# Local transformer: the floor under the sums of squares as a tensor_reduce over pairs

**Profiler page.** The page is one execution under the profiler, slowest core; times in us unless marked ns, Lnnn a source line. Parts: engine busy times, 40 slices in busy tenths (PEclk is TensorE's granted clock), DMA queues, the critical chain, the costliest instruction groups (busy, mean ns, idle before and its releaser), DMA issues.

```text
span 761.1 us, 19757 instructions; the slowest of 8 cores (741.1 to 761.1 us)
## 1 busy us (share of the span) xinstructions
PE 671.3 (88%) x8224; PEld 436.2 (57%) x8224; DVE 495.3 (65%) x1072; ACT 377.4 (50%) x714; POOL 211.2 (28%) x196
## 2 busy tenths in 40 slices
PE   6988887999979987997878999999999899999975
PEld 4334453778854643443335666666666666666663
DVE  4454445455655456563657878888888888887843
ACT  4544333534423241334335666666666666666643
POOL 3101111000010031000345445445445544544410
PEclk8877777789999997898989999999999999999999
DMA  8960000000000000000001212322232322311110
GB/s 259 324 219 1 0 1 0 2 1 1 1 1 1 0 2 1 1 1 1 1 22 29 61 51 58 86 75 50 80 82 62 84 69 68 85 47 26 30 31 11
DMA packets 12760, 36.59 MB, mean 48 GB/s; under 512 B 2432, under 2 KB 2944, under 8 KB 12288
## 3 DMA queue, kind: packets, MB, share of 16 engines
q1 hardware_dynamic: 12672, 35.34, 16.2%
HBM read 26.48 MB, written 0.20 MB: 35 GB/s over the span
## 4 chain that ended last, share of the span: by engine, by line
PE 53%; ACT 14%; issue 13%; DVE 13%; DVEq 5%; POOL 1%; POOLq 1%; ACTq 0%
PE ps L1745 7%; PE ps L1845 5%; PE ps L1113 3%; DVEq L2071 2%; PE ps L1755 2%; ACT L2047 2%; PE ps L1833 2%; PE ps L882 2%; PE ps L927 2%; PE ps L1370 2%; PE ps L1123 2%; DVE lt_ss L2072 2%; ACT lt_pr L2001 2%; PE ps L118 2%; PE ps L1768 1%
## 5 line engine op out<-in xcount | busy, mean ns | idle before, releaser
L1691 POOL TENSOR_TENSOR lt_qb<-lt_qa,lt_qb 128x1024 f32<-128x1024 f32 x36 | 85.1, 2364 | 144.4 <-DVE lt_qb L2090 144.4
L190 POOL TENSOR_SCALAR x<-x,shift 128x128 f32<-128x128 f32 x24 | 14.9, 636 | 241.5 <-DVE mv L127 241.5
L1745 PE MATMUL ps<-w_layer,lt_xT 128*128 128x512 f32 x144 | 75.3, 630 | 4.7 <-ACT lt_xT L1952 2.4
L1696 POOL TENSOR_TENSOR lt_rot<-lt_qb,lt_rr 128x1024 f32<-128x1024 f32 x36 | 68.4, 1901 | 38.3 <-ACT lt_rr L315 38.3
L2087 DVE TENSOR_TENSOR lt_qa<-ps,lt_rope 128x1024 f32<-128x1024 f32 x36 | 43.9, 1220 | 37.1 <-ACT lt_sq L1959 37.1
L118 PE MATMUL ps<-xnT,tables 128*128 128x512 f32 (+2 forms) x116 | 60.0, 641 | 5.0 <-DVE mv L127 4.7
L1959 ACT ACTIVATE lt_sq<-ps 128x1024 f32<-128x1024 f32 x36 | 36.9, 1025 | 50.6 <-PE ps L1745 50.6
L2090 DVE TENSOR_TENSOR lt_qb<-ps,lt_rope 128x512 f32<-128x512 f32 x72 | 46.0, 681 | 0.0
L2070 DVE TENSOR_REDUCE lt_ss<-lt_sq 128x16 f32<-128x1024 f32 x36 | 43.6, 1211 | 0.0
L1755 PEld LDWEIGHTS ps<-tables,lt_rot 128*128 128x128 f32 x288 | 33.0, 140 | 14.4 <-POOL lt_rot L1696 13.0
L1755 PE MATMUL ps<-tables,lt_rot 128*128 128x128 f32 x288 | 37.4, 273 | 3.7 <-POOL lt_rot L1696 3.7
(11 more groups left out here) (294 smaller groups left out, 1510.4 us busy)
## 6 DMA issues: line engine op xcount, KB each, us to landing
w_layer<-in_layers SPq DMA_DIRECT2D x18, 512.0 KB, 4.4
lt_vals<-lt_vals SPq DMA_DIRECT2D x36, 128.0 KB, 2.4
lt_vals<-lt_vals SPq DMA_DIRECT2D x60, 64.0 KB, 2.6
w_layer<-in_layers SPq DMA_DIRECT2D x6, 576.0 KB, 4.7
w_sublayer<-in_weights SPq DMA_DIRECT2D x1, 3076.0 KB, 30.2
w_sublayer<-in_weights SPq DMA_DIRECT2D x1, 2560.0 KB, 21.0
w_layer<-in_layers SPq DMA_DIRECT2D x6, 384.0 KB, 3.3
tables<-in_tables SPq DMA_DIRECT2D x1, 1777.5 KB, 13.8
```

The costliest lines, as they stand in the source:

```text
L1691: pool.tensor_tensor(qb[:, c], qa[:, c], qb[:, c], ALU.add)
L1696: pool.tensor_tensor(rot[:, c].rearrange(heads, c=HD), qb[:, c].rearrange(heads, c=HD), rr[:, c].unsqueeze(2).broadcast_to([P, HEADS, HD]) ...
L1745: last = pe.matmul(ps[:, a, :], turned_input(n), weights(n).qkv[:, a * BANK:(a + 1) * BANK], start=True, stop=True)
```

**Starting point.**

| what | value |
|---|---|
| time, median of 3 runs | 764.05 us (763.71 to 768.14) |
| the profiled execution: its own time, and its span | 762.59 us, 761.1 us |
| spans of the cores | 741.1 to 761.1 us; die 0 749.1, die 1 757.4 us |
| granted TensorE clock, die 0, die 1 | 0.951, 0.931 |
| busy, share of the span | PE 88%, DVE 65%, ACT 50%, POOL 28% |
| 500 to 560 us (local transformer), busy of 60 us | PE 56.06, DVE 50.24, ACT 38.39, POOL 29.02 us; granted clock 1.00 |
| L2072 over the span | 36 operations, min/median/max 174/805/1271 ns |

**Reference program.**

```python
# 8 sublayers, each x = x + layernorm(sublayer(layernorm(x))); the last one:
DIM, DEPTH, HEADS, DIM_HEAD, WINDOW = 128, 6, 16, 64, 32
QK_SCALE = 8.0
def l2norm(t):
    return t / jnp.maximum(jnp.linalg.norm(t, axis=-1, keepdims=True), 1e-12)
def attn_layer(x, Wqkv, qs, ksc, Wo):
    q, k, v = jnp.split(x @ Wqkv, 3, -1)          # then split into 16 heads of 64
    q = l2norm(q) * qs
    k = l2norm(k) * ksc
    q = q * cos * scale + rotate_half(q) * sin * scale
    k = k * cos * inv + rotate_half(k) * sin * inv
    out = local_attention(q, k, v)                # windows of 32, looks back one window
    return out @ Wo
for i in range(DEPTH):
    x = attn_layer(shift_tokens(x), ...) + x
    x = ffn_layer(shift_tokens(x), ...) + x
```

**Patch.** The sums go to the first of two places for each head, the floor stands ready in the second place from the start, and a reduction with max over the pair writes a new tile, which ScalarE reads.

```diff
-        ss = sb("ss", [P, 2, HEADS])
+        ss = sb("ss", [P, 2, HEADS, 2])
+        floored = sb("floored", [P, 2, HEADS])
...
-                inverse_sqrt(act, rr[:, c], ss[:, c], logs[:, c], scale=NORM_SCALE).then_inc((S.q_inverse, S.k_inverse)[c], 1)
+                inverse_sqrt(act, rr[:, c], floored[:, c], logs[:, c], scale=NORM_SCALE).then_inc((S.q_inverse, S.k_inverse)[c], 1)
...
                 dve.wait_ge((S.q_squared, S.k_squared)[c], n + 1)
-                dve.tensor_reduce(ss[:, c], sq[:, c].rearrange(heads, c=HD), AX_X, ALU.add)
+                dve.tensor_reduce(ss[:, c, :, 0], sq[:, c].rearrange(heads, c=HD), AX_X, ALU.add)
                 dve.drain()
-                dve.tensor_scalar(ss[:, c], ss[:, c], NORM_FLOOR, None, ALU.max).then_inc((S.q_summed, S.k_summed)[c], 1)
+                dve.tensor_reduce(floored[:, c], ss[:, c], AX_X, ALU.max).then_inc((S.q_summed, S.k_summed)[c], 1)
...
+            dve.memset(ss[:, :, :, 1], NORM_FLOOR)
             dve.memset(xT[HALF:P, :, 0:1], 0.0).then_inc(S.edge_zeroed, 1)
```

**After the run.** The edit saved 0.97% of the run time.

| what | before | after |
|---|---|---|
| time, median of 18 runs each, side by side | 765.89 us | 756.88 us |
| ratio, 95% interval | | 0.9903 (0.9863 to 0.9943) |
| span of the profiled execution, its slowest core | 761.1 us | 754.9 us |
| VectorE busy, that core | 495.3 us | 481.0 us |
| walk through the local transformer, from the start of the first floor to that of the last, median of the 8 cores | 344.45 us | 335.0 us |

The account below looks back on a forecast made before the run. The prediction put the query floor, held by GpSimd's addition, on the chain of waits that bounds the local transformer. Saving 0.53 us in each of 18 steps, 9.5 us, from 764.05 us gave 754.5 us, range 750.5 to 759.5.

Parts of the forecast that it names:

- likeliest outcome: Whole kernel: faster by over 1%, chance 0.78, against 0.16 for within 1% and 0.06 for slower by over 1%.
- The hold is GpSimd's: Query floor in the local transformer: the tensor_scalar is held until GpSimd's addition ends, 0.81 us against 0.17 for the keys.
- The form of the instruction decides, not the tile: Floor on VectorE: a tensor_reduce isn't held, as the one on 1,024 squares took 1.21 us inside the same addition.
- The size of the new instruction: Floor as a tensor_reduce over 32 elements: about 0.2 us, wherever GpSimd is.
- The keys gain nothing: Key floor: no gain, since GpSimd's addition had already ended when it began; it took 0.17 us.
- The sum: Local transformer: TensorE uses its 0.53 us of idle time ahead of `lt_nrm` in 18 steps, 9.5 us in all.
- A second wait behind the first: Query steps: another wait behind the removed one could keep half of the gain.
- The term that was off: Filling of the pipeline, where the floor took up to 1.27 us: perhaps 2 us more gain.
- The way to slower: Variances' tensor_scalar (`lt_sd`) held through GpSimd's 1.90 us multiplication: `lt_nrm` 1.3 us later per step, 787 us; slower by over 1%: 0.06.

**Why the prediction was right, and where a term was off.**

The main cause: before the change, VectorE's tensor_scalar on the query sums (128x16 elements, both operands in SBUF) was held until GpSimd's addition on 128x1024 elements, open beside it, had ended. It took 0.81 us instead of 0.17 us in the steady steps, on the path that sets the pace. The tensor_reduce that took its place isn't held: 36 of 36 take 185 to 189 ns. The walk through the local transformer, from the first floor to the last, fell from 344.45 to 335.0 us, and the time by 1% (ratio 0.9903, 0.9863 to 0.9943). The prediction's likeliest outcome, faster by over 1%, is not settled by that: the ratio lies just short of the line and its interval on both sides of it.

- **The hold is GpSimd's.** The prediction said that the tensor_scalar waits for GpSimd's addition, and read it from two ends that fall together: the floor's at 536.36 and the addition's at 536.34. Shown: with the old instruction kept and the addition made to wait until the floor was laid, all 36 floors took 174 to 177 ns. By the Trainium skill's page "SBUF — State Buffer", section "Who interferes with whom", VectorE and GpSimd share a port pair as an exclusive lock, and a tensor_scalar in a two-port mode takes it; the trace agrees, with 0.81 us ending with the addition. That this tensor_scalar ran in such a mode is shown by no run here.
- **The form of the instruction decides, not the tile.** The prediction said that a tensor_reduce isn't held, and took this from the reduction over 1,024 squares, 1.21 us inside the same addition. Shown: with the new tile and layout but a tensor_scalar, the query floor took 0.82 us and the walk 344.5 us; as a tensor_tensor of the same two places it took 0.81 us and the walk 343.35 us. By the same section of the Trainium skill, a tensor_reduce never contends on this chip and a tensor_tensor with both inputs in SBUF does; the traces agree in both, with 186 ns and 0.81 us.
- **The size of the new instruction**, about 0.2 us by estimate, measured 0.186 us.
- **The keys gain nothing.** Shown: with the change made for the queries alone the walk behind the second step was 296.0 us, against 295.9 us with both changed and 304.3 us before.
- **The sum.** The prediction had 0.53 us, TensorE's idle time ahead of `lt_nrm`, in each of 18 steps: 9.5 us. The walk holds 18 query floors and lost 9.45 us: 0.53 us each. The match isn't exact in its parts: the 18 stretches from a query floor to the key floor lost 10.4 us in all, and the 17 stretches behind them grew by 1.1 us. A second wait behind the first, which the prediction said could keep half of the gain, kept about a tenth. The predicted 754.5 us stands against 756.88 us; 1.84 us of that gap is that the kernel before had a median of 765.89 us in the runs beside it and not the 764.05 us that the prediction started from.
- **The term that was off** is the extra of perhaps 2 us from the filling of the pipeline, where floors took up to 1.27 us. There two query floors lost 1.1 us each, but their stretches up to the key floor only 0.44 us each (9.17 to 8.73 us, and 9.78 to 9.34 us), less than a steady step. Key floors held there for 1.25 and 0.68 us, with the tensor_scalar left to the keys, cost nothing that can be seen.
- **The way to slower** was that the tensor_scalar on the variances would be held by GpSimd's multiplication in its turn, for 787 us. It didn't come: all 18 took 152 to 154 ns. Part of that is that it ends ahead of the multiplication (537.47 against 537.59 in the step shown). But there was no hold to fear either: with the floor left out, the same instruction ran for 0.15 us wholly inside an open addition. Why an instruction on 128x1 elements isn't held, where one on 128x16 is, stays open.

What limits now: in the query half of the step TensorE goes from matmul to matmul without a gap, and with the floor left out altogether the walk behind the second step is 295.5 us, 0.3 us less, which is within the spread of the cores. In the key half the chain of waits still runs in part through ScalarE, among it loads of its function tables of 1.28 us each. Moving the tensor_scalar behind the statistics, instead of replacing it, brought 2.55 us of the walk: it wasn't held there (0.17 us), but it ended 2.16 us behind the start of the reduction, 2.09 before, so `lt_rr` came no sooner, and ScalarE, which takes the query sums ahead of the variances, kept `lt_nrm` behind it too. Which of the two branches could carry how much alone stays open.

**What to carry to other kernels.**

Here a small VectorE instruction whose length came in two values, the long one ending with a GpSimd instruction, was being held, and the profile counted the hold as busy time. Look up where GpSimd's instructions end before you take such a length for work. If it lies on the path, put the step into a form that the trace shows unheld (here a tensor_reduce over pairs, with the constant stored in the second place), and don't delay GpSimd to make room: here that cost 23.3 us, where the form gained 9.45.

**What the runs showed of the hardware.**

- A tensor_scalar with a strided SBUF source (every second element) was held as the dense one: 0.82 and 0.81 us.
- A tensor_tensor on 128x16 elements with both inputs in SBUF was held for the same time, 0.81 us; a tensor_scalar on 128x1 elements wasn't, 0.15 us inside an open addition, nor was one on 128x128 that reads PSUM, 0.41 us inside GpSimd's multiplication.
- GpSimd's addition took 2.35 to 2.38 us (median 2.36 to 2.37) before, after, and with the tensor_tensor beside it: in these pairs only VectorE waited. In the steps shown GpSimd's instruction was the one that had begun first; the other order wasn't run.
- The reduction over 32 elements for each partition took 11 ns more than the unheld tensor_scalar over 16 (185 to 174 ns).
